# Moving expert slot tiles of a fused graph layer from its last stage to beside its second neighbour sum

### What is the reference?

```python
xn = layernorm(x)
h1 = relu(gcn_conv(xn, gW1, gb1, edges))      # h = x @ W; sum over edges of h[src] * norm, into dst
g  = gcn_conv(h1, gW2, gb2, edges)            # 12500 x 256, the sum is taken over 128 columns, before W2
m  = mixer(xn)                                # linear attention, 8 heads, then an MLP, both with layer norms
x2 = x + g + m
xm = layernorm(x2)
_, idx = top_k(xm @ Wg + bg, 2)               # 8 experts, 2 chosen per row
mask = one_hot(idx, 8).sum(-2)
h = gelu(xm @ W1[e] + b1[e])                  # 256 -> 512, per expert
y = h @ W2[e] + b2[e]                         # 512 -> 256
out = x2 + sum over e of y[e] * mask[e]
```

### Which lines change?

- Each part has 2T + 7 slot tiles instead of 2T + 8, so 242 in all; the slots of two tiles still form a pair, and the last pair of a part has one tile.
- Beside the second sum a slot tile starts every 4 slots, so four per step instead of three; in the drain, one every 5 slots, as before.
- The experts of the fourth, fifth and sixth part start at steps 95, 107 and 115 instead of 99, 111 and 122. By the plan, slots before step 104 hold 188 slot tiles instead of 171, and 50 of 242 start at or after step 108 instead of 65 of 248.
- The last part's scatter (four pairs of node tiles, in the drain) reads its rows from four buffers of its own in `gathered_rows`, which are free once the sum has ended, with semaphores of their own, instead of from the two buffers shared by all scatters.

```diff
 SCATTERED_AT = [34, 56, 76, 90, 102]
-EXPERTS_AT = [42, 64, 83, 99, 111, 122]
+EXPERTS_AT = [42, 64, 83, 95, 107, 115]
 STREAMED_TO = 108
...
         self.d_xs = [self.dram(f"expert_in_rows{k}", [n * P, C]) for k, n in enumerate(self.slot_tiles)]
-        self.d_ys = [self.dram(f"expert_out_rows{k}", [n * P, C]) for k, n in enumerate(self.slot_tiles)]
+        self.d_ys = [self.dram(f"expert_out_rows{k}", [(n - 1) * P, C]) for k, n in enumerate(self.slot_tiles)]
         self.phase_sems = []
...
         take = k.carve(k.work[:, 1600:2700])
-        self.xm = [take(2 * k.C)[0:P].rearrange("p (b c) -> p b c", c=k.C) for _ in range(2)]
+        rows = lambda take: take(2 * k.C)[0:P].rearrange("p (b c) -> p b c", c=k.C)
+        self.xm = [rows(take) for _ in range(2)]
+        take = k.carve(k.rows_flat[:, k.EPT * k.F:])
+        self.late = [rows(take) for _ in range(k.parts[-1][1] // 2)]
+        self.late_in = [k.sem(f"scatter_late_in{b}") for b in range(len(self.late))]
+        self.free, self.sent_late = k.sem("scatter_rows_free"), k.sem("scatter_sent_late")
...
     def wait_sent(self, eng, part):
 
+        if part == len(self.upto) - 1:
+            eng.wait_ge(self.sent_late, 64 * len(self.late))
+            part -= 1
         for b in range(2):
             eng.wait_ge(self.sent[b], 64 * len(range(b, self.upto[part], 2)))
...
@@ -1641,26 +1649,41 @@
         b = m % 2
         if m == 0:
             self.mixer.wait_done(sp)
+        for h in range(2):
+            sp.wait_ge(self.gate.xm_st[h], tile // 2 * 32 + 32)
+        if part == len(self.upto) - 1:
+            b = m - self.upto[-2]
+            if b == 0:
+                sp.wait_ge(self.free, 1)
+            move_rows(sp, self.late[b], k.pair_rows(k.d_xm, tile), self.late_in[b])
+            return
         if m > 1:
             sp.wait_ge(self.sent[b], m // 2 * 64)
-        for h in range(2):
-            sp.wait_ge(self.gate.xm_st[h], tile // 2 * 32 + 32)
         move_rows(sp, self.xm[b], k.pair_rows(k.d_xm, tile), self.x_in[b])
...
     def pool(self, pool, n, e, summed):
         k, nc = self.k, self.k.nc
+        if (n, e) == (k.NS, 8):
+            pool.wait_ge(summed, k.NS * 2 + 4)
+            pool.sem_inc(self.free, 1)
         due = self.todo.get(n * k.EPT + e)
         if due is None:
             return
         m, part, tile = due
         b = m % 2
         pool.wait_ge(self.routes.routed, part + 1)
-        pool.wait_ge(self.x_in[b], m // 2 * 32 + 32)
+        if part == len(self.upto) - 1:
+            b = m - self.upto[-2]
+            pool.wait_ge(self.late_in[b], 32)
+            rows, sent = self.late[b], self.sent_late
+        else:
+            pool.wait_ge(self.x_in[b], m // 2 * 32 + 32)
+            rows, sent = self.xm[b], self.sent[b]
         for h in range(2):
             for c in range(2):
                 nc.gpsimd.indirect_dma_start(
                     k.d_xs[part], bass.IndirectOffsetOnAxis(ap=k.slots[:, c, tile + h:tile + h + 1], axis=0),
-                    self.xm[b][:, h, :], None).then_inc(self.sent[b], 16)
+                    rows[:, h, :], None).then_inc(sent, 16)
...
-        self.at, self.part, self.local = {}, [], []
+        self.at, self.part, self.local, self.pair = {}, [], [], []
         u, at = 0, 0
         for part, first in enumerate(EXPERTS_AT):
             at = max(at, first * k.EPT)
-            for i in range(k.slot_tiles[part]):
+            assert 2 * k.parts[part][1] * P + k.NE * (P - 1) < k.slot_tiles[part] * P
+            for i in range(k.slot_tiles[part] - 1):
                 self.at[at] = u
                 self.part.append(part)
                 self.local.append(i)
+                self.pair.append(k.slot_pairs[part] + i // 2)
                 u += 1
-                at += 5
-                if at % k.EPT == 15 and at < STREAMED_TO * k.EPT:
-                    at += 1
-        self.tiles = u
+                at += 4 if at < STREAMED_TO * k.EPT else 5
+        self.tiles, self.half = u, [i % 2 for i in self.local]
+        self.through = [sum(pair <= v for pair in self.pair) for v in range(self.pair[-1] + 1)]
         self.streamed = sum(at < STREAMED_TO * k.EPT for at in self.at)
         assert STREAMED_TO >= k.NT + LAG + 3 and list(self.at.values()) == sorted(self.at.values())
...
-        at = (k.slot_pairs[self.part[u]] + self.local[u] // 2) * 4
+        at = self.pair[u] * 4
...
-            if u % 2 == 0:
+            if self.half[u] == 0:
                 sp.wait_ge(self.routes.routed, self.part[u] + 1)
...
         u = self.due(n, e, -14)
-        if u is not None and u % 2 == 0:
-            v = u // 2
+        if u is not None and self.half[u] == 0:
+            v = self.pair[u]
             if self.local[u] == 0:
                 self.scatters.wait_sent(sp, self.part[u])
             if v >= 3:
-                sp.wait_ge(s["turned"], u - 4)
+                sp.wait_ge(s["turned"], self.through[v - 3])
             move_rows(sp, self.x[v % 3], k.pair_rows(k.d_xs[self.part[u]], self.local[u]), self.x_in[v % 3])
         u = self.due(n, e, 15)
-        if u is not None and u % 2 == 1:
-            v = u // 2
+        if u is not None and self.through[self.pair[u]] == u + 1:
+            v = self.pair[u]
             sp.wait_ge(s["kept"], u + 1)
-            move_rows(sp, k.pair_rows(k.d_ys[self.part[u]], self.local[u] - 1), self.y[v % 2], self.y_st[v % 2])
+            if self.half[u]:
+                move_rows(sp, k.pair_rows(k.d_ys[self.part[u]], self.local[u] - 1), self.y[v % 2], self.y_st[v % 2])
+            else:
+                move_rows(sp, k.tile_rows(k.d_ys[self.part[u]], self.local[u]), self.y[v % 2][:, 0, :], self.y_st[v % 2])
...
-            sp.wait_ge(self.y_st[b], 32 * len(range(b, self.tiles // 2, 2)))
+            sp.wait_ge(self.y_st[b], 32 * len(range(b, len(self.through), 2)))
...
-                                      k.W2e[:, ds(self.W2_ids[u % 2] * (k.HC * k.C) + c * k.C, k.C)],
+                                      k.W2e[:, ds(self.W2_ids[self.half[u]] * (k.HC * k.C) + c * k.C, k.C)],
...
-            v = u // 2
+            v = self.pair[u]
...
-                mm = nc.tensor.transpose(self.bank(self.turns, u)[:, a * P:(a + 1) * P], self.x[v % 3][:, u % 2, a * 128:(a + 1) * 128],
+                mm = nc.tensor.transpose(self.bank(self.turns, u)[:, a * P:(a + 1) * P], self.x[v % 3][:, self.half[u], a * 128:(a + 1) * 128],
...
-            if u % 2 == 0:
+            if self.half[u] == 0:
                 dve.wait_ge(self.routes.routed, self.part[u] + 1)
...
-            nc.vector.tensor_copy(self.W1[u % 4], k.W1e[:, ds(self.W1_ids[u % 2] * (2 * k.H), 2 * k.H)]).then_inc(s["W1"], 1)
+            nc.vector.tensor_copy(self.W1[u % 4], k.W1e[:, ds(self.W1_ids[self.half[u]] * (2 * k.H), 2 * k.H)]).then_inc(s["W1"], 1)
...
-            nc.vector.tensor_tensor(self.y[v % 2][:, u % 2, :], self.bank(self.ybanks, u)[0:P, 0:k.C],
-                                    k.b2e[:, ds(self.b2_ids[u % 2] * k.C, k.C)], ALU.add).then_inc(s["kept"], 1)
+            nc.vector.tensor_tensor(self.y[v % 2][:, self.half[u], :], self.bank(self.ybanks, u)[0:P, 0:k.C],
+                                    k.b2e[:, ds(self.b2_ids[self.half[u]] * k.C, k.C)], ALU.add).then_inc(s["kept"], 1)
```

More of the change, by code:

```diff
@@ L1744, in sp @@
             sp.dma_start(self.W1[u % 4].rearrange("p (a k h) -> p a k h", a=1, k=2),
-                         k.t["ffn_W1"][:, ds(self.ids[u % 2], 1), :, :]).then_inc(self.W1_in[u % 4], 16)
+                         k.t["ffn_W1"][:, ds(self.ids[self.half[u]], 1), :, :]).then_inc(self.W1_in[u % 4], 16)
         u = self.due(n, e, -14)
-        if u is not None and u % 2 == 0:
-            v = u // 2
+        if u is not None and self.half[u] == 0:
+            v = self.pair[u]
             if self.local[u] == 0:
@@ L1847, in dve @@
                 dve.wait_ge(s["hT"], (u - 1) * k.HC)
-            nc.vector.tensor_copy(self.b1[u % 2], k.b1e[:, ds(self.b1_ids[u % 2] * k.HC, k.HC)]).then_inc(s["b1"], 1)
+            nc.vector.tensor_copy(self.b1[u % 2], k.b1e[:, ds(self.b1_ids[self.half[u]] * k.HC, k.HC)]).then_inc(s["b1"], 1)
         u = self.due(n, e, -5)
@@ L1852, in dve @@
                 dve.wait_ge(self.W1_loaded, 16 * k.NE)
-            if u % 2 == 0 or u == self.streamed:
+            if self.half[u] == 0 or u == self.streamed:
                 dve.wait_ge(self.routes.routed, self.part[u] + 1)
@@ L1856, in dve @@
             dve.wait_ge(s["h"], u - 3)
-            nc.vector.tensor_copy(self.W1[u % 4], k.W1e[:, ds(self.W1_ids[u % 2] * (2 * k.H), 2 * k.H)]).then_inc(s["W1"], 1)
+            nc.vector.tensor_copy(self.W1[u % 4], k.W1e[:, ds(self.W1_ids[self.half[u]] * (2 * k.H), 2 * k.H)]).then_inc(s["W1"], 1)
         u = self.due(n, e, 14)
         if u is not None:
-            v = u // 2
-            if u % 2 == 0:
+            v = self.pair[u]
+            if self.half[u] == 0:
                 self.b2_ids = self.expert_ids(mybir.EngineType.DVE, u)
```

(6 more changed lines are left out.)

### What did one profiled run look like?

How to read it: one execution, slowest core, us unless ns; L and a number is a source line. 1 busy time by engine, 2 the same in 40 slices (tenths; PEclk the granted TensorE clock), 3 DMA queues, 4 the chain that set the end, 5 groups by cost and what they waited for, 6 DMA issues and landing times. The chain is left out here.

```text
span 5082.6 us, 65499 instructions
## 1 busy us (share of the span) xinstructions
PE 3664.3 (72%) x20724; PEld 3186.0 (63%) x20724; DVE 1835.7 (36%) x5362; ACT 1476.5 (29%) x3684; POOL 3705.7 (73%) x3855
## 2 busy tenths in 40 slices
PE   6977776666666666665777664588768877787896
PEld 5866765555555555554556542487658767677786
DVE  7723224444444444442444321123112312222444
ACT  4711112222222222221222100144324333343332
POOL 2277777777777777776777777777777777777786
PEclk8988886666666666665666555599769978888998
DMA  4533332233223323323233223466546646666987
GB/s 145 161 102 109 107 98 84 86 88 88 86 86 91 87 86 90 88 85 107 79 89 92 79 76 93 119 191 187 173 123 197 189 144 184 182 180 189 240 219 186
DMA packets 494615, 646.32 MB, mean 127 GB/s; under 512 B 130888, under 2 KB 403559, under 8 KB 493895
## 3 DMA queue, kind: packets, MB, share of 16 engines
q1 hardware_dynamic: 336580, 372.13, 24.5%
q0 software_dynamic: 157696, 269.98, 19.4%
HBM read 474.54 MB, written 166.74 MB: 126 GB/s over the span
## 5 line engine op out<-in xcount | busy, mean ns | idle before, releaser
L650 POOL DMA_INDIRECT gathered_rows<-g_table,idx x3328 | 3164.8, 951 | 1019.8 <-issue 1012.3
L669 PE MATMUL bank<-onehot,gathered_rows 128*128 128x80 f32 x6656 | 1554.1, 344 | 1197.1 <-DMA gathered_rows<-g_table,idx 1174.1
L669 PEld LDWEIGHTS bank<-onehot,gathered_rows 128*128 128x128 f32 x6656 | 1264.0, 244 | 1536.9 <-DMA gathered_rows<-g_table,idx 1017.4
L713 DVE TENSOR_TENSOR aggT<-aggT,bank 128x80 f32 x416 | 98.9, 238 | 1170.3 <-PE bank L669 1159.8
L1779 PE MATMUL bank<-nodes,aggT 128*125 x1984 | 499.5, 396 | 13.2 <-ACT aggT L1832 8.3
L1779 PEld LDWEIGHTS bank<-nodes,aggT 128*125 128x125 f32 x1984 | 370.2, 197 | 65.2 <-issue 17.7
L1832 ACT ACTIVATE aggT<-bank,work 128x125 f32<-128x125 f32 x992 | 280.0, 368 | 366.7 <-PE bank L1794 291.8
L1794 PE MATMUL bank<-work,aggT 128*128 128x125 f32 x1984 | 287.9, 306 | 41.4 <-ACT aggT L1832 36.6
L1794 PE MATMUL bank<-work,nodes 128*128 128x125 f32 x1984 | 283.5, 303 | 37.2 <-ACT aggT L1832 36.9
L690 DVE TENSOR_TENSOR onehot<-bank,dstT 128x1280 f32<-128x1280 f32 x208 | 308.3, 1482 | 0.2 <-issue 0.2
L1945 POOL DMA_INDIRECT onehot<-expert_out_rows,slots x200 | 253.9, 1269 | 74.6 <-issue 56.2
(11 more groups left out here) (185 smaller groups left out, 4666.0 us busy)
## 6 DMA issues: line engine op xcount, KB each, us to landing
gathered_rows<-g_table,idx POOLq DMA_INDIRECT x3328, 2.5
aggT<-in_ffn_W SPq DMA_DIRECT2D x100, 512.0 KB
nodes<-in_ffn_W SPq DMA_DIRECT2D x91, 512.0 KB
expert_in_rows<-zeros SPq DMA_DIRECT2D x124, 250.0 KB
work<-expert_in_rows SPq DMA_DIRECT2D x124, 224.0 KB
expert_out_rows<-aggT SPq DMA_DIRECT2D x124, 224.0 KB
xnT_tiles<-gathered_rows SPq DMA_DIRECT2D x50, 250.0 KB, 2.8
more<-xnT_tiles SPq DMA_DIRECT2D x100, 125.0 KB, 2.2
```

The costliest lines, as they stand in the source:

```text
L650: nc.gpsimd.indirect_dma_start(self.rows[:, k, :], None, table, bass.IndirectOffsetOnAxis(ap=idx[par][:, e:e + 1], axis=0)).then_inc(got[k ...
L669: mm = nc.tensor.matmul(window[w][:, 0:SPAN], self.rows[:, k, :], onehot[par][:, e, :], start=(e % WIN == 0), stop=(e % WIN == WIN - 1))
```

### How fast was the old version?

| | before |
|---|---|
| time, median of 3 | 5090.26 us (5086.98 to 5096.22) |
| the profiled execution | 5084.4 us, span 5082.6 us |
| mean granted clock of TensorE | 0.753 |
| busy: PE, DVE, ACT, POOL | 3664.3, 1835.7, 1476.5, 3705.7 us |
| the last gather of rows starts in | 4680 to 4700 us |
| last fetch of expert rows starts at | 5073.0 us |
| indirect DMAs of POOL | 3328 gathers (both sums), 200 scatters, 200 fetches |

### Did it help?

Change in run time: -0.25%.

The changed kernel takes 5076.56 us (5072.28 to 5080.48) against 5086.98 us (5085.56 to 5096.22) in runs on the same chip; the ratio is 0.9975, 95% interval 0.9964 to 0.9986. It is 10.4 us faster by the medians, where 25 us were forecast for 5065 us; the time lies inside the stated range and is lower by more than 0.2%, but the gain is less than half the forecast.

A forecast was written before the change was run, and what follows sets the result against it. GpSimd was taken to set the pace of the second sum and, with 216 indirect transfers, the drain's length. The terms 8 - 29 - 4 = -25 us gave 5065 us, 8 times in 10 between 5046 and 5096.

The forecast's parts named there:

- GpSimd's pace beside the sum: Beside the second sum: a four-tile step needs 20.2 to 21.4 us of TensorE, just over GpSimd's pace of 20 us.
- What falling behind costs: Beside the second sum: TensorE may lag nearly one step before GpSimd waits; 8 us charged for what four stretches don't absorb.
- The wait for stored rows: In the drain: GpSimd's waits of 16.6 + 0.6 us for expert rows being stored can go, with 15 fewer tiles left.
- The wait for the last scatter's rows: In the drain: own buffers let the late rows be loaded ahead, removing GpSimd's 12.0 us wait before the last scatter.
- Faster fetches: In the drain: fewer weight copies of VectorE beside the fetches may give 4 us more.
- The way to the other side: Beside the second sum: single banks and in-order waits stretch four-tile steps to 23 us, +55 us, total 5112 us; slower 0.14.

### Why the prediction had the sign and the place but not the size

The main cause of the gain: GpSimd, which issues every indirect transfer and is the pace of the drain, no longer waits for the last part's expert rows (12.6 us at once before, 0.3 us after). Closing the gaps in the plan of the drain, which the change also does, gives nearly the same net gain by itself: with nothing changed but the starts of the fifth and sixth part (steps 107 and 115, still three tiles per step, 2T + 8 slot tiles and shared buffers), the kernel took 5072.7 us against 5082.2 us, where the whole change took 5071.1 us on the same chip. The starts alone left 5.6 us of the longest wait. With one slot tile less per part and the own buffers as well, but still three tiles per step, it was gone (0.3 us), and the kernel took 5066.0 us against 5081.4 us (ratio 0.9973). One slot tile less per part alone left 10.9 us of it. So moving tiles to beside the sum was not needed for the gain: the change itself, with four tiles per step, has the ratios 0.9975 and 0.998. Its drain is shorter than with three (375.0 us in its profile; 380.1 with three tiles per step and everything else, 385.9 with the starts alone, 391.4 before), but its sum pays that back with 8 us.

**GpSimd's pace beside the sum.** The forecast was that a four-tile step needs 20.2 to 21.4 us of TensorE, hardly over a step, and that the gathers would not slow. The gathers did not slow, 41 in 50 us as before, and TensorE needed somewhat less than forecast: 49.4 of 50 us busy at clock 1.00, so 19.8 us of a step of 20, and once such steps were under way its lag behind the gathers (from the start of a gather to the start of its matmul) grew by less than 0.1 us a step. The granted clock is 1.00 in these stretches and 0.50 in those without tiles, and in the traces it is at one of these two levels at any time, other values being averages over a window; the Trainium skill, "TensorE: Matmul & The Clock Gate", section "What's actually happening", has the same two levels, 2.4 and 1.2 GHz.

**What falling behind costs.** The forecast charged 8 us, on the reasoning that TensorE may lag nearly a step before the indices for the next gathers are held up. The size fits (the change added 7.8 us to the sum, 8.2 us of it waits), and that is luck in part, for the mechanism was another and this step was wrong: no gather was held up for a sum. GpSimd's scatters waited for their rows, whose load SP issues 15 slots ahead in its plan, but in order behind W1 loads that wait for TensorE. Nor did the lag come from the four-tile steps themselves. It was 6.2 us after ten such steps and 13.5 us one step later, when VectorE was busy with the routing of the next part (8.09 of 10 us), a tile's Gelu waited 4.9 us for VectorE and TensorE 3.3 us for the Gelu, and the granted clock fell to 0.85 and 0.81. In the four profiles with four tiles per step GpSimd stood idle before the scatters of the third, fourth and fifth part, and all twelve idle times go with this lag: 0.8 to 2.7 us at a lag of 10.3 to 12.5 us, 4.4 to 5.9 us at 14.0 to 15.1 us, 9.4 us at 19.0 us. Over the three scatters that is 8.2 and 8.7 us in the two executions of the change, 9.4 us with shared buffers and 15.9 us with the late loads moved. There was no such wait with three tiles per step. So slack is the shortest distance in any queue that passes the lag on, here SP's, not the one in the sum. The Trainium skill, "PSUM — Partial Sum Buffer", section "Engine vs sequencer instructions", calls the queues of ScalarE, VectorE and GpSimd strict FIFO. The trace agrees for GpSimd: the 4.45 us that the scatter's first transfer waited at 4027.8 us were lost to the gathers behind it as well.

**The wait for stored rows, -17.2 us forecast.** 16.6 + 0.6 us became 3.0 + 0.6 us, so -13.6 us; the short pieces of 0.3 us are the pause between any two transfers, which the forecast should not have counted as removable. The reason given was that 15 fewer tiles are left for the drain. So many fewer are not needed, and three fewer alone do not help. With one slot tile less per part and nothing else, so three fewer in the drain, 10.9 us of the longest wait stayed and the time was 5079.1 us against 5081.4 us, no difference. The last part begins where its slot lies in the plan, and before it TensorE stood half idle (busy 11.2 of 20 us). The last expert matmul ended 355 us after the last gather before and 358 us with one slot tile less per part; 345 us with the starts alone, which left 5.6 us of the wait; 334 us with three tiles per step, one slot tile less per part and closed gaps, which removed it; and 279 us in the change. The last 55 us removed no wait for these rows.

**The wait for the last scatter's rows, -12 us forecast.** This is the step that failed by most: 12.0 us became 8.1 us (9.7 us in a second profile of the change). Own buffers take away a wait for a buffer, but the load was still issued late: SP came to it at 4799.7 us, behind output stores that wait for VectorE's sums. With shared buffers put back the wait was 9.9 us and the kernel took 5072.2 us, ratio 0.998, that of the change. With the four loads issued 32 slots earlier into the own buffers the wait was gone and the kernel took 5064.1 us on the same chip, ratio 0.9961.

**Faster fetches, -4 us forecast.** With 15 fewer weight copies on VectorE, the 200 fetches took 254.9 us against 253.9 us before: nothing was gained.

So in the profiled pair the neighbour sum ended 8.7 us later (about 1 us of it from before the slot tiles) and the drain was 16.4 us shorter, -7.7 us together, and -10.4 us by the medians, where +8, -29 and -4 had been added up. The way to the other side, four-tile steps of 23 us, did not come.

Open: why the lag that the routing leaves differs from one execution to the next (10 to 19 us at the scatters; at the largest the clock was 0.53 for 10 us), how the drain's gain divides between closed gaps and one slot tile less per part, since the kernel with the gaps closed alone and the one with both ran on different chips and the latter has the own buffers too, and how much own buffers alone are worth, which lies within the spread of the runs.

### What carries over to other kernels?

A wait at the end of a statically planned pipeline is not yet a lack of throughput: look first whether the last stage starts where the plan puts it with its engine idle just before, since moving its start may do what moving work does. Slack must be counted in every in-order queue that the lagging engine holds up, the one that issues the loads too, and not only in the one that carries the main data. An engine that is full but keeps pace has no room to recover from one short disturbance, so look for what disturbs it just before the wait. A buffer of its own helps a load only when the load is also issued earlier in its queue's order.

### What did the runs show of the hardware?

TensorE was busy 49.37 of 50 us, at a granted clock of 1.00, while it also served a stream of gathers (3300 to 3350 us; 82 of its 362 matmuls belong to the 41 gathers), and its lag behind them grew by less than 0.1 us a step. In a stretch without tiles, where the same kernel used TensorE 20.8 of 50 us, the granted clock was 0.50 (3600 to 3650 us). It was 0.67 on average over the first 50 us of the drain, where the kernel before had 0.93. Between 3978 and 3998 us its lag grew by 7.3 us, though its waits for ScalarE and VectorE came to 4.0 us; the granted clock was 0.85 and 0.81 in the two stretches of 10 us. GpSimd left a pause of 0.3 us between two indirect transfers also where the profile shows nothing to wait for (1430 such pauses, 436.0 us in all, before gathers from 2600 to 4640 us).
